# Attention with feed-forward: all projections ahead of the transposes in each TensorE slot

## What was changed

Nearly every "B" job becomes an "A" job in the same slot, with the same bank and in the same place of the list; one job of the last attention batch stays "B". No function is changed.

```diff
--- before.py
+++ after.py
@@ -52,24 +52,24 @@
 
 
 STEADY = [
-    (0, "A", "F1", 2, 2, 0), (0, "B", "Q", 3, 0, 1), (1, "A", "F1", 3, 2, 2), (1, "B", "X", 0, -1, 0),
-    (2, "A", "W", 0, 1, 1), (3, "A", "Q", 0, -1, 2), (3, "A", "W", 1, 1, 0), (3, "B", "F2", 0, 2, 1),
-    (4, "B", "Q", 1, -1, 2), (5, "A", "F2", 1, 2, 0), (5, "A", "HT", 0, 1, 1), (6, "A", "F1", 0, 1, 2),
-    (6, "B", "Q", 2, -1, 0), (7, "A", "KV", 0, -1, 1), (7, "A", "F1", 1, 1, 2)]
+    (0, "A", "F1", 2, 2, 0), (0, "A", "Q", 3, 0, 1), (1, "A", "F1", 3, 2, 2), (1, "A", "X", 0, -1, 0),
+    (2, "A", "W", 0, 1, 1), (3, "A", "Q", 0, -1, 2), (3, "A", "W", 1, 1, 0), (3, "A", "F2", 0, 2, 1),
+    (4, "A", "Q", 1, -1, 2), (5, "A", "F2", 1, 2, 0), (5, "A", "HT", 0, 1, 1), (6, "A", "F1", 0, 1, 2),
+    (6, "A", "Q", 2, -1, 0), (7, "A", "KV", 0, -1, 1), (7, "A", "F1", 1, 1, 2)]
 SPECIAL = {
 
     -1: [(0, "A", "X", 0, -1, 0), (0, "A", "KV", 0, -1, 1), (0, "A", "Q", 0, -1, 2)],
 
     0: [(1, "A", "Q", 1, 0, 2), (2, "A", "Q", 2, 0, 0), (2, "A", "Q", 3, 0, 1), (2, "A", "X", 0, -1, 0),
-        (3, "B", "Q", 0, -1, 2), (4, "A", "BT", 0, 0, 0), (4, "B", "Q", 1, -1, 2),
-        (5, "B", "Q", 2, -1, 0), (6, "B", "KV", 0, -1, 1)],
-
-    B - 1: [(0, "A", "F1", 2, 2, 0), (0, "B", "Q", 3, 0, 1), (1, "A", "F1", 3, 2, 2), (2, "A", "W", 0, 1, 1),
-            (2, "B", "W", 1, 1, 0), (3, "A", "F2", 0, 2, 2), (3, "B", "F2", 1, 2, 1), (5, "A", "HT", 0, 1, 0),
+        (3, "A", "Q", 0, -1, 2), (4, "A", "BT", 0, 0, 0), (4, "A", "Q", 1, -1, 2),
+        (5, "A", "Q", 2, -1, 0), (6, "A", "KV", 0, -1, 1)],
+
+    B - 1: [(0, "A", "F1", 2, 2, 0), (0, "A", "Q", 3, 0, 1), (1, "A", "F1", 3, 2, 2), (2, "A", "W", 0, 1, 1),
+            (2, "A", "W", 1, 1, 0), (3, "A", "F2", 0, 2, 2), (3, "A", "F2", 1, 2, 1), (5, "A", "HT", 0, 1, 0),
             (6, "A", "F1", 0, 1, 2), (6, "A", "F1", 1, 1, 1), (7, "A", "F1", 2, 1, 0), (7, "B", "F1", 3, 1, 2)],
 
 
-    B: [(2, "A", "W", 0, 1, 1), (3, "A", "W", 1, 1, 2), (3, "B", "F2", 0, 2, 0), (4, "B", "F2", 1, 2, 1),
+    B: [(2, "A", "W", 0, 1, 1), (3, "A", "W", 1, 1, 2), (3, "A", "F2", 0, 2, 0), (4, "A", "F2", 1, 2, 1),
         (5, "A", "HT", 0, 1, 0), (PAIRS, "A", "F1", 0, 1, 2), (PAIRS, "A", "F1", 1, 1, 1),
         (PAIRS, "A", "F1", 2, 1, 0), (PAIRS, "A", "F1", 3, 1, 2), (PAIRS, "A", "F2", 0, 1, 1),
         (PAIRS, "A", "F2", 1, 1, 0)],
```

## What the kernel has to compute

```python
xn = layernorm(x, g_in)
q = (xn @ Wq).reshape(b, n, H, DH).transpose(0, 2, 1, 3) * scale
k, v = split(xn @ Wkv)                     # null_kv is put in front of both
sim = einsum('bhid,bjd->bhij', q, k) + bias
attn = softmax(where(causal or masked, neg, sim))
out = einsum('bhij,bjd->bhid', attn, v) ... @ Wo
r = layernorm(out, g_out)
h = layernorm(r) * ln_gamma + ln_beta
z = silu(h @ w1 + fc1_bias) @ w2 + fc2_bias
return x + r + 0.5 * z
```

## The kernel as it stood

| what | value |
|---|---|
| median of 3 runs | 456.15 us (455.46 to 460.9) |
| profiled execution, its span | 459.6 us |
| PE, busy | 411.8 us, 90% |
| DVE, busy | 361.9 us, 79% |
| ACT, busy | 310.2 us, 67% |
| POOL, busy | 238.6 us, 52% |
| chain that ended last | PE 39%, DVE 25%, issue 17%, ACT 7%, POOL 7% |
| one steady batch (scores of slot 3 at 242.49 and at 291.75) | 49.3 us |
| stretch 240 to 290 us | PE busy 47.36, DVE 43.07, ACT 37.97, granted clock 1.00 |

### Its profile

One profiled execution on the slowest core, in us unless ns is written; L12 is line 12 of the kernel. 1 busy time (PEld: TensorE's weight loads), 2 busy tenths in 40 slices (PEclk: granted clock), 3 DMA queues, 4 the chain that ended last, 5 costly groups with the idle time before them and its releaser, 6 DMA issues.

```text
span 459.6 us, 10844 instructions
## 1 busy us (share of the span) xinstructions
PE 411.8 (90%) x3244; PEld 363.8 (79%) x3244; DVE 361.9 (79%) x1226; ACT 310.2 (67%) x976; POOL 238.6 (52%) x289
## 2 busy tenths in 40 slices
PE   5676997786999999899989999999989999959996
PEld 5575985575988978798878788888879788849895
DVE  4476589879797898969896989789887978488555
ACT  2386579647788577956886688758795788358313
POOL 4259245446365627744566455563674376443244
PEclk9569599798899999999999999999999999979999
DMA  7642060100000010001000010001000000000000
GB/s 238 236 173 92 5 202 2 49 1 0 2 28 2 13 35 29 0 0 46 26 0 0 11 34 26 0 11 34 26 0 11 11 23 1 13 13 2 24 23 24
DMA packets 12763, 16.85 MB, mean 37 GB/s; under 512 B 2368, under 2 KB 10816, under 8 KB 12608
## 3 DMA queue, kind: packets, MB, share of 16 engines
q1 hardware_dynamic: 11872, 14.59, 9.8%
q10 hardware_dynamic: 864, 1.92, 1.2%
HBM read 14.41 MB, written 2.10 MB: 36 GB/s over the span
## 4 chain that ended last, share of the span: by engine, by line
PE 39%; DVE 25%; issue 17%; ACT 7%; POOL 7%; DMA 2%; DVEq 1%; SPq 0%; ACTq 0%; POOLq 0%
PE G_ps L1097 8%; PE G_ps L1099 7%; PE G_ps L1098 7%; DVE score L924 6%; PE O_ps L1226 5%; PE T_ps L1210 4%; POOL score L475 3%; DVE scratch L824 3%; DVE pT L948 3%; ACT score L634 3%; PE S_ps L1191 2%; PE S_ps L1196 2%; DVE score L939 2%; DMA scratch<-in_wq 2%; DVE o_l L953 2%
## 5 line engine op out<-in xcount | busy, mean ns | idle before, releaser
L634 ACT ACTIVATE score<-score,neg_max 128x129 f32<-128x129 f32 (+1 forms) x256 | 113.6, 447 | 39.6 <-DVE neg_max L924 39.2
L475 POOL TENSOR_TENSOR score<-maskrow,bias 128x386 f32<-128x386 f32 x128 | 118.6, 951 | 11.0 <-PE T_ps L1210 9.6
L924 DVE CUSTOM_DVE_ANT_0 score<-S_ps,score 128x129 f32<-128x129 f32 (+1 forms) x256 | 76.2, 352 | 20.4 <-PE S_ps L1197 20.3
L505 POOL TENSOR_TENSOR y_l<-scratch,y_h 128x512 fp32r<-128x512 f32 x28 | 36.0, 1287 | 87.9 <-ACT y_h L627 87.9
L643 ACT ACTIVATE score<-score,rdenom 128x128 f32<-128x128 f32 (+1 forms) x128 | 51.2, 449 | 35.6 <-DVE rdenom L932 35.6
L1226 PE MATMUL O_ps<-pT,v_live 128*64 128x256 f32 (+1 forms) x512 | 58.4, 350 | 13.0 <-DVE o_l L953 12.5
L1226 PEld LDWEIGHTS O_ps<-pT,v_live 128*64 128x64 f32 x512 | 33.7, 140 | 32.8 <-issue 20.9
L1210 PE MATMUL T_ps<-ident,score 128*128 128x128 f32 x384 | 55.0, 281 | 5.1 <-DVE score L939 4.5
L939 DVE TENSOR_SCALAR score<-score,rdenom 128x128 f32<-128x128 f32 (+1 forms) x128 | 57.2, 488 | 2.3
L1210 PEld LDWEIGHTS T_ps<-ident,score 128*128 128x128 f32 x384 | 45.1, 146 | 6.6 <-issue 6.4
L634 ACT ACTIVATION_READ_ACCUMULATOR score<-score,neg_max 128x1 f32 x256 | 48.3, 189 | 0.0
(11 more groups left out here) (115 smaller groups left out, 1179.7 us busy)
## 6 DMA issues: line engine op xcount, KB each, us to landing
xs<-in_x SPq DMA_DIRECT2D x8, 256.0 KB, 2.7
scratch<-in_q SPq DMA_DIRECT2D x4, 512.0 KB, 3.5
scratch<-in_s SPq DMA_DIRECT2D x4, 512.0 KB, 4.4
scratch<-in_x SPq DMA_DIRECT2D x8, 256.0 KB, 2.7
out_rows<-out_sb SPq DMA_DIRECT2D x16, 128.0 KB, 1.7
bias<-in_bias_rows SPq DMA_DIRECT2D x1, 1544.0 KB, 7.5
scratch<-in_wq SPq DMA_DIRECT2D x2, 512.0 KB, 10.9
scratch<-in_wo SPq DMA_DIRECT2D x2, 512.0 KB, 3.5
```

Source lines behind the costliest of these rows:

```text
L475: g.tensor_tensor(score[:, h % RING, :], maskrow[:, :], bias[:, h, :], ALU.subtract).then_inc(score_bias, 1)
L634: a.activation(score[:, s, c:c + w], score[:, s, c:c + w], ACT.Exp, bias=neg_max[:, s, qt:qt + 1], scale=-1.0, accum_out=denom[:, s, qt:qt ...
L924: v.tensor_tensor_reduce(out=score[:, s, c:c + w], in0=S_ps[i][:, s0:s0 + w], in1=score[:, s, c:c + w], scale=1.0, scalar=3.0e38, op0=ALU. ...
```

## On the chip

New time over old: 1.143, so slower.

The changed kernel takes 524.87 us (median of 4 runs, 520.55 to 528.6) against 458.52 us (455.46 to 461.67) for the kernel before, measured beside it: a ratio of 1.143, interval 1.131 to 1.155. It is slower, by 66 us in the medians and by 60.9 us between the two profiled executions (520.5 and 459.6 us). A time is the median of all executions of a kernel and a ratio uses the undisturbed ones alone, so the two can differ by about half a per cent.

The account below looks back on a forecast made before the run. VectorE was taken to pace most slots. Six batches at about +8.3 us give 50; about 5 at the ends is offset by perhaps 5 of removed TensorE waits: 456 + 50 = 506, predicted 505 us, range 480 to 526.

Parts of the forecast that it names:

- The mechanism: In VectorE's chain: an "A" job, drained in its own slot, makes VectorE wait for ScalarE's exponentials and copies; about +8.3 us per batch.
- three terms of the sum: Six steady batches add 50 us, the first and last about 5, and removed TensorE waits give back perhaps 5.
- VectorE and not TensorE paces most slots: In the steady batches VectorE sets most slots' length; TensorE issues in order and waits little.
- TensorE was not to gain: On TensorE, moving the projections in front of the transposes recovers at most 17 us of waits.
- The 17 us of waits: TensorE's waits for o_l ahead of the value product, 12.5 us, and for the normalised scores, 4.5 us.
- The growth of a steady batch: Over the slots of a 49.3 us batch, later copies and waits on VectorE add about 8.3 us.
- the relief: Slot 7, relieved of late copies, gives back 0.7 us.
- The first and the last batch: Outside the six steady batches, the first and the last batch add about 5 us.
- The alternative: ScalarE and VectorE absorb earlier jobs in idle time and the 17 us of waits disappear: 440 us; faster by over 2%, 0.03.

## Review

### Why the prediction was right

The prediction said slower, 505 us in a range of 480 to 526; the change measured 524.87 us, 1.1 us inside the upper end. The mechanism was right. That the time still lay inside the range owes something to the range's width, since three terms of the sum were off and all to the same side.

The main cause of the measured outcome is VectorE's in-order queue. A job of side A is drained (copied from PSUM by ScalarE, then its low part subtracted by VectorE) in the slot that computes it, ahead of the copy of the transposes and of the normalisation, and VectorE has to stand still there until ScalarE has done the slot's exponentials and the job's copies. Its wait for the query copies grew from 19.0 to 61.1 us. With the drains alone moved and TensorE's order left as it was, the kernel took 539.51 us; with TensorE's order alone moved, 463.23 us, against 458 us for the kernel before. With everything as in the change but VectorE's subtractions for the moved jobs put behind the normalisation that opens the next slot, it took 474.34 us, and a steady batch 50.4 instead of 58.2 us.

The steps, one by one:

- That VectorE and not TensorE paces most slots (a slot is the work on one pair of heads, eight to a batch): shown only in part for the kernel before. VectorE had no wait above 0.15 us in slots 0, 1, 2 and 5 of a steady batch, yet over the batch it waited more (5.71 us) than TensorE (2.19 us); both were nearly full. In the changed kernel the step holds: VectorE's waits for TensorE's scores, which open a slot, fell from 20.3 to 5.8 us.
- That TensorE was not to gain: right. The 17 us of waits ahead of transposes and value products were the ceiling of what the new order could recover. The wait for the low part of the attention output went from 12.5 to 11.6 us, and those for the normalised scores ahead of their transposes from 5.1 to 5.3 us. The prediction counted on perhaps 5 us back from them; not 1 us came. TensorE's waits grew instead, by 25.1 us for the normalised rows ahead of their transposes (X) and by 15.8 us (9.6 to 25.4) ahead of the transposes for the feed-forward (HT), since VectorE produces both late. With the new TensorE order alone the kernel was 1.55% slower.
- The growth of a steady batch: estimated as +8.3 us, measured +8.9 (49.27 to 58.19). By slots, estimate and measurement: slot 0 +3.1 and +2.77; slot 1 +1.0 and +0.93; slot 2 -0.4 and -0.14; slot 3 +1.0 and +0.89; slot 4 +2.2 and +2.17; slot 5 none and none; slot 6 +2.1 and +2.41; slot 7 -0.7 and -0.10. In slot 0 VectorE's wait for the query copies was 2.12 us where there had been none. In slot 3 VectorE waited 1.94 us for TensorE's second feed-forward product (F2) ahead of the low part of the attention output, as forecast. In slot 2 the drain of X was gone, but VectorE waited 0.71 us for TensorE's output projection (W) instead. In slot 7 the relief did come, as the key subtraction starts 3.41 us after the slot's start instead of 4.10, and was lost again behind it: VectorE's last operation of the slot now fell under one of GpSimd and took 1.22 us, where it had come behind it and taken 0.68 us. The six middle batches, from 75.9 us on in the kernel before, grew by 51.5 us in all, where 50 was forecast.
- The first and the last batch: sized at +5 us, measured +9.5 us. The first attention batch grew by 4.05 us, the last by 3.7 up to its last slot, the tail by 1.4 and the start by 0.3.
- So the sum misses in three terms: the 5 us that did not come back, 4.5 us at the ends and 1.5 us in the middle. That is the 11 us by which the profiled growth (60.9 us) exceeds the forecast's 50. The remaining 5 us to the medians' 66 is the spread of the runs.
- The alternative, that ScalarE and VectorE absorb the jobs in idle time: a part was absorbed, as VectorE's waits for the scores shrank by 14.5 us. But most of the moved waits stand in slots where VectorE had no idle time to give: its waits over the whole span grew by 62.5 us (84.9 to 147.4), 59.6 of them ended by ScalarE and 3.0 by TensorE.

What the estimate had not seen is how much hangs on the place of the drain within VectorE's slot. With VectorE's subtractions put at the slot's end, the wait went (61.1 to 18.1 us) and 35 us came back, but the slot's query subtraction then pushed the normalisation of the next rows into GpSimd's operations; there it took 2.23 us instead of 0.73, TensorE idled for 3.00 us, and the steady batches stayed at 52.4 to 53.6 us. That the transposes X stood ahead of those of the softmax weights on TensorE was not the reason: with X put back the kernel took 494.49 us, no better than 489.83. VectorE's order was: subtracting after the normalisation, not before it, shortened slot 0 from 8.86 to 7.22 us.

### What to carry to other kernels

Where one table sets the order of several engines, a change meant for one of them has to be read on each: find for every moved job who drains it, in which queue, and what stands behind it there. In an in-order queue, a result that another engine must first copy belongs behind the work that is ready; one slot of delay had hidden that copy at no cost. A wait that TensorE shows (12.5 us here) is no reason to move its work as long as the engine it waits for is the one that sets the slot's length.

### What the runs showed of the hardware

VectorE's normalisation from SBUF to SBUF took more than twice its time while GpSimd ran its own operations on tiles in SBUF. For a 128x256 tile it took a median of 0.41 us in the changed kernel. In the steady batches of the kernel with VectorE's subtractions at the slot's end, where it fell under GpSimd, it took 1.08 to 1.23 us. The Trainium skill, page "SBUF — State Buffer", section "SBUF: two separate sides", says that VectorE and GpSimd share a pair of ports: when VectorE runs in a two-port mode, or has two inputs in SBUF beside a GpSimd operation that reads SBUF, the one that starts first holds the pair for its whole instruction while the other is blocked. The trace of that kernel agrees: GpSimd's operation started first, at 252.28 us, and of the two normalisations from 252.46 to 254.69 us the first ended at 253.69, just behind GpSimd's end at 253.54. GpSimd's operations nearly kept their length (1.26 us there against 1.27 us apart from it, and 1.92 against 1.83 us for the two behind it).

The granted clock fell with TensorE's waits. After an idle time of 3.97 us ahead of the transposes of the normalised rows in the changed kernel, these four transposes took 1.03 us and the next six 1.49 us, where the kernel before, with the transposes in the other order, shows 0.60 and 0.82 us. The first two lines are of the changed kernel, the last two of the kernel before:

```profile
265.67 1.03 PE L1111 MATMUL G_ps<-ident,xn 128*128 128x128 f32 x4 [3.97 <-DVE xn L911]
266.49 1.49 PE L1210 MATMUL T_ps<-ident,score 128*128 128x128 f32 x6
...
282.65 0.82 PE L1210 MATMUL T_ps<-ident,score 128*128 128x128 f32 x6
283.30 0.60 PE L1111 MATMUL G_ps<-ident,xn 128*128 128x128 f32 x4
```

The granted clock of the changed kernel is 0.50 from 266 to 269 us, which is the lower level, 1.2 instead of 2.4 GHz. The mean clock of the profiled executions went from 0.940 to 0.911 with it. The Trainium skill, page "TensorE: Matmul & The Clock Gate", section "What's actually happening", says that the clock falls back to 1.2 GHz when TensorE has been idle; the rows agree. In the changed kernel it was an effect more than a cause, as far as the trace tells: of the 9.3 us by which VectorE's waits in a steady batch grew, 7.7 us ended with ScalarE, and TensorE was busy 224 of the 260 us from 140 to 400 us at a granted clock of 0.94. In the kernel with only the query jobs moved it did lengthen a slot: TensorE needed 7.43 us at mostly the lower level for work that took 5.35 us before, and VectorE waited 2.19 us for it. What the clock added to the 66 us was not measured by itself.
